# Masked attention on one core: a section's output is kept in one of two tiles and turned two sections later, in another place of the order

## The chip, the cores and the metric

The kernel runs on one core of one Trainium2 chip. The metric is the device time of one execution in microseconds (us), as the median of a few executions.

## The reference, cut to what matters

The reference is one block of a network with four parts after each other: a rotary cross attention, a quantised feed-forward, a masked cross attention with 16 heads of width 16, and a last feed-forward. Only the third part is touched:

```
def _heads(x):                       # (b, s, 256) -> (b, 16, s, 16)
    ...
q = _heads(query_states @ Wq.T + bq)     # query_states: 2 x 512 x 256
k = _heads(key_states @ Wk.T + bk)       # key_states:   2 x 1024 x 256
v = _heads(value_states @ Wv.T + bv)
scores = jnp.einsum('bhqd,bhkd->bhqk', q, k) / jnp.sqrt(jnp.float32(DH))
verse_bias = (verse_positions > 0).astype(scores.dtype)[:, None, None, :] * 2.0
pad_bias = (1.0 - attention_mask)[:, None, None, :] * -10000.0
scores = scores + verse_bias + pad_bias
probs = jax.nn.softmax(scores, axis=-1)
ctx = jnp.einsum('bhqk,bhkd->bhqd', probs, v)
```

## The kernel before

The function `attend_masked` does this part. It is cut into 16 **sections**; section n is batch n % 2 and head pair n // 2, so it is two heads with 512 queries and 1024 keys. Each section has 4 **units** (`u`), and a unit has 4 score products (`j`): two key tiles of 128 for each of the two heads. A unit is issued in two **halves**, of two score products each. In this text s0 to s15 are the 16 score products of a section and m0 to m15 the 16 products for row maxima that are issued beside them.

TensorE, VectorE and ScalarE each run a fixed order written in the code, and meet only at semaphores:

- TensorE, per score product: `score(n, u, j)` writes scores, keys on the partitions, into one of three PSUM tiles `ring`, and beside it `maximum(...)` computes scores with queries on the partitions into `wide`, for the row maxima of a section that comes one or two sections later (`maxima_of`). `wide` has four banks, and a bank is free once VectorE has reduced it (`s_red`).
- ScalarE takes each ring tile through `Exp` into `probs` (L1732).
- TensorE multiplies `probs` with the values into `acc` (`attend`, L1644) one unit later, in two halves of 256 columns. The last unit's `attend` comes as one piece of 512 columns in the first half of the next section's unit 0.
- `output_out` (ScalarE, L1718) copies the finished `acc` to the SBUF tile `out_t`. It stands behind the first two exponentials of the next section. `acc` may be written again only after it.
- `turn_output` (TensorE, L1660) multiplies four blocks of `out_t` with `fold`, which turns it so that queries are on the partitions, into a ring tile; `normalise` (VectorE, L1791 and L1793) takes a reciprocal of the denominators and multiplies, and writes `attn_rows`.
- `negate_max` (VectorE, L1774 to L1782) joins the row maxima of the next section, `turn_max` (TensorE, L1627) transposes them into a ring tile, `place_max` (ScalarE, L1712) copies them out, and two DMAs put them beside the queries; the next section's first score waits for these.

The three ring tiles are dealt by numbers. A section has 18 items: 16 scores, one turned output (`OUT_ITEM`) and one turned maximum (`NEG_ITEM`), and item i uses tile i % 3. Before writing an item, TensorE waits in `ring_free` until the reader of the item three places earlier has finished. Before the change the output is item 10 and the maximum is item 11: both are turned after each other in unit 2, between its two halves, and what is turned there is the output of section n-1. On VectorE, `negate_max(n + 1)` stands at the start of unit 2, and `normalise(n - 1)` between its two pairs of reductions.

Of the kernel before, what the change touches and what calls it, by code (L numbers as in the profile page):

```python
# [17 lines left out]
P = 128  # L18
D = 256
KC = D // P  # L20
# [1471 lines left out]
def attend_masked(nc, A, K, M, F):  # L1492
# [11 lines left out]
    with ExitStack() as ctx:  # L1504
# [5 lines left out]
        neg_t = sb("neg_t", [4, S])  # L1510
        out_t = sb("out_t", [P, S])
        fold = sb("fold", [P, 64])
# [13 lines left out]
        small = sb("small", [P, 4])  # L1526
        OUT_ITEM, NEG_ITEM = 10, 11
        later = values[:, :, :, :, :, :].rearrange("p n t h a d -> p (n t h a d)")
        second = second_queries(nc, ctx, K, M, {
            "x_norm": later[:, 0:NT * D].rearrange("p (t d) -> p t d", d=D),  # L1530
            "q": later[:, NT * D:NT * D + 2 * S].rearrange("p (i s) -> p i s", s=S),
            "w_t": out_t[:, :].rearrange("p (k o) -> p k o", k=KC),
            "x_t": slots[:, 0:4, :].rearrange("p i s -> p (i s)").rearrange("p (k t) -> p k t", k=KC),
# [5 lines left out]
        def score_item(u, j):  # L1539

            return 4 * u + j + (2 if 4 * u + j >= OUT_ITEM else 0)

        def exps_until(n, item):

            return 16 * n + item + 1 - (2 if item >= NEG_ITEM else 1 if item == OUT_ITEM else 0)

# [42 lines left out]
        def _(pe):  # L1589
            def ring_free(n, item):  # L1590

                before = item - BANKS
                if before < 0:
                    n, before = n - 1, before + ITEMS
                if n < 0:
                    pe.wait_ge(s_neg_t, 1)
                elif before == NEG_ITEM and n + 1 < SECTIONS:
                    pe.wait_ge(s_neg_t, n + 2)
                elif before == OUT_ITEM and n > 0:
                    pe.wait_ge(s_norm, n)  # L1600
                else:
                    pe.wait_ge(s_exp, exps_until(n, before))
# [48 lines left out]
            def turn_output(n):  # L1651
                pe.wait_ge(s_out_t, n + 1)
                if n + 1 < SECTIONS:
                    ring_free(n + 1, OUT_ITEM)
                else:
# [3 lines left out]
                for qt in range(QT):  # L1659
                    mm = pe.matmul(ring[OUT_ITEM % BANKS][:, qt * 64:(qt + 1) * 64], out_t[:, qt * P:(qt + 1) * P],  # L1660
                                   fold[:, :], start=True, stop=True)
# [20 lines left out]
            for n in range(SECTIONS):  # L1682
                pe.wait_ge(s_negdma, 32 * (n + 1))
                for u in range(UNITS):
# [3 lines left out]
                    for half in range(2):  # L1688
                        if u == 2 and half == 1:
                            if n > 0:  # L1690
                                turn_output(n - 1)
                            if n + 1 < SECTIONS:
                                turn_max(n + 1)
                        for j in (2 * half, 2 * half + 1):
                            score(n, u, j)
# [4 lines left out]
                        elif n > 0 and half == 0:  # L1700
                            attend(n - 1, UNITS - 1, slice(0, S))
            attend(SECTIONS - 1, UNITS - 1, slice(0, S))
            turn_output(SECTIONS - 1)

        @block.scalar
        def _(act):
# [7 lines left out]
            def output_out(n):  # L1714
                act.wait_ge(s_av, UNITS * (n + 1))
                if n > 0:
                    act.wait_ge(s_turned, n)
                act.activation(out_t[:, :], acc[:, :], ACT.Copy).then_inc(s_out_t, 1)  # L1718

# [41 lines left out]
        def _(dve):  # L1761
# [23 lines left out]
            def normalise(n):  # L1785
                b, pair = n % NB, n // NB
                turned = ring[OUT_ITEM % BANKS][:, 0:QT * 64].rearrange("p (t h c) -> p t h c", t=QT, h=2)
                dve.wait_ge(s_turned, n + 1)
# [51 lines left out]
            for n in range(SECTIONS):  # L1840
                for u in range(UNITS):
# [3 lines left out]
                    if u == 2 and n + 1 < SECTIONS:  # L1845
                        negate_max(n + 1)
                    for h in range(2):
                        if u == 2 and h == 1 and n > 0:
                            normalise(n - 1)
# [270 lines left out]
```

## Time and profile before

| | |
|---|---|
| median of 3 runs | 781.29 us (779.8 to 781.91) |
| the profiled execution | 781.04 us, its span 779.3 us |
| busy, TensorE / VectorE / ScalarE | 91% / 83% / 62% of the span |
| masked sections (first score to last normalisation) | about 549 to 742 us of the span |

The span is what the profile's records cover; the 1.7 us between it and the time of that execution lie outside of them. In the rows of the profile, PE is TensorE's matmul, PEld its weight load, DVE is VectorE and ACT is ScalarE. A TensorE instruction on 32-bit data can stand as two records; "x8" for an `attend` of four products is such a case. TensorE's ends are modelled, so the text goes by starts wherever it can.

### The profile page before, as it was taken

How to read it: one execution, taken by the hardware profiler on the slowest of the kernel's cores; microseconds unless marked ns; L12 is line 12 of the kernel's file. 1: busy time of each engine (PE TensorE's matmuls, PEld its weight loads, DVE VectorE, ACT ScalarE, POOL GpSimd, SP SyncE). 2: the span in 40 equal slices, each digit the busy share in tenths (PEclk: the TensorE clock that was granted, in tenths of full speed). 3: DMA queues.
4: the chain of work that ended last, by engine and by line, in shares of the span. 5: the costliest groups of instructions: out<-in, count | busy, mean ns of one | idle time of the engine just before them, and what ended most of it. 6: DMA issues, size and time to landing. Idle time of an engine off the chain costs nothing. (4 is left out here: it accounts for less than half of the span.)

```text
span 779.3 us, 11854 instructions
## 1 busy us (share of the span) xinstructions
PE 711.0 (91%) x4255; PEld 384.5 (49%) x4256; DVE 649.8 (83%) x1059; ACT 481.5 (62%) x763; POOL 262.5 (34%) x317
## 2 busy tenths in 40 slices
PE   3479999999999999999989977768999999999978
PEld 3455555555555555555434854433343443443354
DVE  7846998999989999998887976968899999999054
ACT  3847676767676776766653145611588788788730
POOL 2004767666666666566763200000402000000000
PEclk9879999999999999999999979857699999999999
DMA  8000000000000000000077259956122000000001
GB/s 232 1 27 14 14 29 14 15 28 28 27 7 22 14 28 15 14 13 15 1 264 231 97 70 118 115 63 169 62 43 42 2 3 2 2 2 2 1 10 54
DMA packets 29890, 37.22 MB, mean 48 GB/s; under 512 B 7121, under 2 KB 20481, under 8 KB 29833
## 3 DMA queue, kind: packets, MB, share of 16 engines
q1 hardware_dynamic: 27556, 36.01, 19.8%
q10 hardware_dynamic: 2276, 0.46, 0.4%
q8 instruction: 34, 0.56, 0.3%
q14 instruction: 24, 0.19, 0.1%
HBM read 24.90 MB, written 11.04 MB: 46 GB/s over the span
## 5 line engine op out<-in xcount | busy, mean ns | idle before, releaser
L803 POOL TENSOR_TENSOR rot_pair_sum<-rot_probs 128x256 f32<-128x256 f32 x256 | 232.8, 942 | 170.0 <-DVE rot_probs L870 170.0
L1766 DVE TENSOR_REDUCE msk_half_max<-msk_wide 128x1 f32<-128x512 f32 x256 | 158.9, 683 | 12.0 <-PE msk_wide L1609 11.6
L1732 ACT ACTIVATE msk_probs<-msk_ring 128x512 f32<-128x512 f32 x256 | 136.9, 596 | 22.0 <-PE msk_ring L1618 20.3
L734 ACT ACTIVATE rot_probs<-rot_scores 128x1024 f32<-128x1024 f32 x128 | 124.2, 1025 | 35.9 <-PE rot_scores L577 29.9
L591 PE MATMUL rot_acc<-rot_probs,rot_values 128*64 128x512 f32 x512 | 123.2, 602 | 0.0
L870 DVE TENSOR_SCALAR rot_probs<-rot_probs 128x1024 f32<-128x1024 f32 x128 | 101.0, 800 | 13.5 <-ACT rot_probs L734 13.4
L1609 PE MATMUL msk_wide<-mk_keys,mq_queries 50*128 50x512 f32 x256 | 100.7, 484 | 3.4 <-DVE msk_half_max L1766 1.8
L1618 PE MATMUL msk_ring<-mq_queries,mk_keys 52*128 52x512 f32 x256 | 96.5, 458 | 5.0 <-ACT msk_probs L1732 4.8
L707 ACT ACTIVATE rot_swapped<-rot_proj 32x512 f32<-32x512 f32 x128 | 72.2, 564 | 34.8 <-PE rot_proj L545 33.4
L1644 PE MATMUL msk_acc<-msk_probs,kept_values 128*32 128x256 f32 (+1 forms) x896 | 79.7, 428 | 0.4 <-ACT msk_probs L1732 0.4
L1618 PEld LDWEIGHTS msk_ring<-mq_queries,mk_keys 52*128 52x128 f32 x256 | 41.3, 190 | 63.3 <-ACT msk_probs L1732 38.4
L591 PEld LDWEIGHTS rot_acc<-rot_probs,rot_values 128*64 128x64 f32 x512 | 32.3, 136 | 63.2 <-issue 55.7
L890 DVE RECIPROCAL rot_rden<-rot_den 128x256 f32<-128x256 f32 x32 | 55.8, 1747 | 4.2 <-PE rot_den L602 4.2
L577 PE MATMUL rot_scores<-rot_q_hi,rot_k_hi 64*128 64x512 f32 x256 | 57.5, 445 | 0.1
L882 DVE TENSOR_TENSOR rot_total<-rot_total,rot_pair_sum 128x1024 f32<-128x1024 f32 x32 | 49.1, 1533 | 9.3 <-POOL rot_pair_sum L803 9.3
L577 PE MATMUL rot_scores<-rot_q_lo,rot_k_hi 64*128 64x512 f32 x256 | 50.6, 391 | 0.0
L577 PE MATMUL rot_scores<-rot_q_hi,rot_k_lo 64*128 64x512 f32 x256 | 50.1, 388 | 0.0
L1609 PEld LDWEIGHTS msk_wide<-mk_keys,mq_queries 50*128 50x128 f32 x256 | 43.2, 196 | 11.8 <-DVE msk_half_max L1766 9.0
L577 PEld LDWEIGHTS rot_scores<-rot_q_hi,rot_k_hi 64*128 64x128 f32 x256 | 23.9, 183 | 37.7 <-issue 31.7
L1644 PEld LDWEIGHTS msk_acc<-msk_probs,kept_values 128*32 128x32 f32 x896 | 17.7, 108 | 39.5 <-ACT msk_probs L1732 21.5
L545 PE MATMUL rot_proj<-early_ctxT_hi,rot_w_hi 128*128 128x512 f32 x64 | 23.9, 456 | 8.5 <-DVE rot_w_lo L826 7.4
L565 PE MATMUL rot_den<-rot_wv_hi,early_ctxT_hi 128*128 128x256 f32 x128 | 29.1, 309 | 2.5 <-ACT rot_values L718 2.5
(277 smaller groups left out, 1117.3 us busy)
## 6 DMA issues: line engine op xcount, KB each, us to landing
mk_keys<-scratch_keys_hi SPq DMA_DIRECT2D x8, 512.0 KB
scratch_attended_t<-rot_out_t SPq DMA_DIRECT2D x14, 256.0 KB, 2.0
prep_ctx_rows<-in_ctx SPq DMA_DIRECT2D x2, 1024.0 KB, 8.2
early_ctxT_hi<-scratch_attended_t SPq DMA_DIRECT2D x1, 2048.0 KB, 10.2
scratch_keys_hi<-early_latT_hi SPq DMA_DIRECT2D x8, 256.0 KB, 2.9
scratch_keys_lo<-early_latT_lo SPq DMA_DIRECT2D x8, 256.0 KB, 4.4
mk_keys<-scratch_keys_lo SPq DMA_DIRECT2D x4, 512.0 KB
early_ctxT_lo<-scratch_attended_t SPq DMA_DIRECT2D x1, 1536.0 KB, 13.5
```

What stands on the lines that cost most here:

```text
L577: mm = pe.matmul(scores[kt % 2][:, h * S:(h + 1) * S], k[b][rows, at], q[b][rows, :], start=i == 0, stop=i == len(parts) - 1)
L591: mm = pe.matmul(acc[rows, :], slot[:, kt % 2, n // NB % 2, rows], probs[kt % 4][:, h * S:(h + 1) * S], start=kt == 0, stop=kt == KT - 1)
L707: last = act.activation(swapped[dst, :], proj[src, :], ACT.Copy)
L734: act.activation(probs[kt % 4][:, :], scores[kt % 2][:, :], ACT.Exp, scale=DH0 ** -0.5) \
L803: last = pool.tensor_tensor(pair_sums[PAIR_SLOT[g]][:, at], first[:, at], second[:, at], ALU.add)
L870: dve.tensor_scalar(slot[:, :], slot[:, :], EXP_HI, EXP_LO, ALU.min, ALU.max).then_inc(s_clip, 1)
L890: dve.reciprocal(rden[:, half], den[:, half]).then_inc(s_rden, 1)
L1609: pe.matmul(wide[h][:, half * S:(half + 1) * S], queries[n % NB][rows, n // NB, qt * P:(qt + 1) * P], keys[n % NB][rows, n // NB, half * S ...
L1618: pe.matmul(ring[item % BANKS][:, :], keys[n % NB][rows, n // NB, kt * P:(kt + 1) * P], queries[n % NB][rows, n // NB, :], start=True, sto ...
L1644: mm = pe.matmul(acc[at:at + 32, cols], values[:, n, 2 * u + part, h, :, :].rearrange("p a d -> p (a d)"), probs[(4 * unit + j) % SLOTS][: ...
L1732: act.activation(probs[(4 * unit + j) % SLOTS][:, :], ring[score_item(u, j) % BANKS][:, :], ACT.Exp) \
L1766: dve.tensor_reduce(half_max[n % 2][:, qt, h, half:half + 1], wide[h][:, half * S:(half + 1) * S], AX.X, ALU.max).then_inc(s_red, 1)
```

## The change

There are two `out_t` tiles; the second is the tile `w_rows`, whose weights have been used by then. Section n writes tile n % 2. The output is no longer turned in unit 2 of the next section but in unit 0 of the section after that, in the half that has no `attend`, after s3 and its maximum. It is ring item 4 now, so that s4 to s9 are items 5 to 10. `normalise(n - 2)` stands ahead of VectorE's reductions of unit 1. The last but one output is turned in section 15 in the place where the maximum is turned in other sections.

```diff
-        out_t = sb("out_t", [P, S])
+        out_t = [sb("out_t", [P, S])[:, :], M["w_rows"][:, :, :].rearrange("p o i -> p (o i)")]
-        OUT_ITEM, NEG_ITEM = 10, 11
+        OUT_ITEM, NEG_ITEM = 4, 11
         def score_item(u, j):
-            return 4 * u + j + (2 if 4 * u + j >= OUT_ITEM else 0)
+            return 4 * u + j + (1 if u >= 1 else 0) + (1 if 4 * u + j >= 10 else 0)
         def exps_until(n, item):
-            return 16 * n + item + 1 - (2 if item >= NEG_ITEM else 1 if item == OUT_ITEM else 0)
+            return 16 * n + item + 1 - (2 if item >= NEG_ITEM else 1 if item >= OUT_ITEM else 0)
+        def turned_item(n):
+            return NEG_ITEM if n == SECTIONS - 2 else OUT_ITEM
...
                 elif before == NEG_ITEM and n + 1 < SECTIONS:
                     pe.wait_ge(s_neg_t, n + 2)
-                elif before == OUT_ITEM and n > 0:
+                elif before == NEG_ITEM:
                     pe.wait_ge(s_norm, n)
+                elif before == OUT_ITEM and n > 1:
+                    pe.wait_ge(s_norm, n - 1)
...
             def turn_output(n):
                 pe.wait_ge(s_out_t, n + 1)
                 if n + 1 < SECTIONS:
-                    ring_free(n + 1, OUT_ITEM)
+                    ring_free(min(n + 2, SECTIONS - 1), turned_item(n))
...
                         if u == 2 and half == 1:
-                            if n > 0:
-                                turn_output(n - 1)
                             if n + 1 < SECTIONS:
                                 turn_max(n + 1)
+                            else:
+                                turn_output(n - 1)
...
                         elif n > 0 and half == 0:
                             attend(n - 1, UNITS - 1, slice(0, S))
+                        elif n > 1:
+                            turn_output(n - 2)
...
             def output_out(n):
                 act.wait_ge(s_av, UNITS * (n + 1))
-                if n > 0:
-                    act.wait_ge(s_turned, n)
-                act.activation(out_t[:, :], acc[:, :], ACT.Copy).then_inc(s_out_t, 1)
+                if n > 1:
+                    act.wait_ge(s_turned, n - 1)
+                act.activation(out_t[n % 2][:, :], acc[:, :], ACT.Copy).then_inc(s_out_t, 1)
...
                     if u == 2 and n + 1 < SECTIONS:
                         negate_max(n + 1)
+                    if u == 1 and n > 1:
+                        normalise(n - 2)
                     for h in range(2):
-                        if u == 2 and h == 1 and n > 0:
+                        if u == 2 and h == 1 and n == SECTIONS - 1:
                             normalise(n - 1)
```

The order on TensorE at unit 0 and 1 of a middle section, before the change, from s2 to the first `attend` of the section, with the semaphores that a row waits for (L1618 is a score, L1609 a maximum, L1644 `attend`):

```order
L1618 MATMUL msk_ring<-mq_queries,mk_keys 128x512 [waits msk_exp]
L1609 MATMUL msk_wide<-mk_keys,mq_queries 128x512 [waits msk_red]
L1618 MATMUL msk_ring<-mq_queries,mk_keys 128x512 [waits msk_exp]
L1609 MATMUL msk_wide<-mk_keys,mq_queries 128x512 [waits msk_red]
L1618 MATMUL msk_ring<-mq_queries,mk_keys 128x512 [waits msk_exp]
L1609 MATMUL msk_wide<-mk_keys,mq_queries 128x512 [waits msk_red]
L1618 MATMUL msk_ring<-mq_queries,mk_keys 128x512 [waits msk_exp]
L1609 MATMUL msk_wide<-mk_keys,mq_queries 128x512 [waits msk_red]
L1644 MATMUL msk_acc<-msk_probs,kept_values 32x256 [waits msk_out_t,msk_values,msk_exp]
```

These are s2, s3, s4 and s5, each with its maximum. The same place of the changed kernel, up to s6 (L1625 is a score there, L1616 a maximum, L1667 `turn_output`, L1651 `attend`):

```order
L1625 MATMUL msk_ring<-mq_queries,mk_keys 128x512 [waits msk_exp]
L1616 MATMUL msk_wide<-mk_keys,mq_queries 128x512 [waits msk_red]
L1667 MATMUL msk_ring<-msk_fold,mk_w_rows 128x64 [waits msk_exp,msk_out_t]
L1667 MATMUL msk_ring<-msk_fold,mk_w_rows 128x64 x3
L1625 MATMUL msk_ring<-mq_queries,mk_keys 128x512 [waits msk_exp]
L1616 MATMUL msk_wide<-mk_keys,mq_queries 128x512 [waits msk_red]
L1625 MATMUL msk_ring<-mq_queries,mk_keys 128x512 [waits msk_exp]
L1616 MATMUL msk_wide<-mk_keys,mq_queries 128x512 [waits msk_red]
L1651 MATMUL msk_acc<-msk_probs,kept_values 32x256 [waits msk_out_t,msk_values,msk_exp]
L1651 MATMUL msk_acc<-msk_probs,kept_values 32x256 x3
L1625 MATMUL msk_ring<-mq_queries,mk_keys 128x512 [waits msk_norm]
```

The four products of the turned output have come in between s3 and s4, and the wait for its normalisation stands at s6.

The order on TensorE in unit 2 before the change, from the turned output to s11:

```order
L1660 MATMUL msk_ring<-msk_fold,msk_out_t 128x64 [waits msk_exp,msk_out_t]
L1660 MATMUL msk_ring<-msk_fold,msk_out_t 128x64 x3
L1627 MATMUL msk_ring<-kept_ident,msk_neg 4x128 [waits msk_exp,msk_neg]
L1627 MATMUL msk_ring<-kept_ident,msk_neg 4x128 x3
L1618 MATMUL msk_ring<-mq_queries,mk_keys 128x512 [waits msk_exp]
L1609 MATMUL msk_wide<-mk_keys,mq_queries 128x512 [waits msk_red]
L1618 MATMUL msk_ring<-mq_queries,mk_keys 128x512 [waits msk_norm]
```

The same place of the changed kernel, from the `attend` ahead of it (L1634 is `turn_max`):

```order
L1651 MATMUL msk_acc<-msk_probs,kept_values 32x256 [waits msk_exp]
L1651 MATMUL msk_acc<-msk_probs,kept_values 32x256 x3
L1634 MATMUL msk_ring<-kept_ident,msk_neg 4x128 [waits msk_exp,msk_neg]
L1634 MATMUL msk_ring<-kept_ident,msk_neg 4x128 x3
L1625 MATMUL msk_ring<-mq_queries,mk_keys 128x512 [waits msk_exp]
L1616 MATMUL msk_wide<-mk_keys,mq_queries 128x512 [waits msk_red]
L1625 MATMUL msk_ring<-mq_queries,mk_keys 128x512 [waits msk_exp]
```

Nothing stands between the `attend` and the transposes that wait for the negated maxima. VectorE's order in a middle section before the change, from one `negate_max` to the next:

```order
L1766 TENSOR_REDUCE msk_half_max<-msk_wide 128x1 x2
L1791 RECIPROCAL msk_rden<-msk_ring 128x8
L1793 TENSOR_TENSOR kept_attn_rows<-msk_ring,msk_rden 128x4x32
L1766 TENSOR_REDUCE msk_half_max<-msk_wide 128x1 x14
L1774 TENSOR_TENSOR msk_row_max<-msk_half_max 128x8
L1779 TENSOR_SCALAR msk_neg<-msk_row_max 128x8
L1782 SCALAR_TENSOR_TENSOR msk_neg<-msk_row_max,msk_neg 128x8
```

And in the changed kernel (L1775 is a reduction, L1800 and L1802 `normalise`, L1783 to L1791 `negate_max`):

```order
L1775 TENSOR_REDUCE msk_half_max<-msk_wide 128x1 x12
L1800 RECIPROCAL msk_rden<-msk_ring 128x8
L1802 TENSOR_TENSOR kept_attn_rows<-msk_ring,msk_rden 128x4x32
L1775 TENSOR_REDUCE msk_half_max<-msk_wide 128x1 x4
L1783 TENSOR_TENSOR msk_row_max<-msk_half_max 128x8
L1788 TENSOR_SCALAR msk_neg<-msk_row_max 128x8
L1791 SCALAR_TENSOR_TENSOR msk_neg<-msk_row_max,msk_neg 128x8
```

The normalisation has moved from 14 reductions ahead of the next negation to 4 ahead of it.

## Rows read from the trace of the kernel before

**Rows 1.** The page: busy time of each engine over the whole span.

```profile
PE 711.0 (91%) x4255; PEld 384.5 (49%) x4256; DVE 649.8 (83%) x1059; ACT 481.5 (62%) x763; POOL 262.5 (34%) x317
```

**Rows 2.** Windows: twelve whole sections together; busy time, clock, DMA share, GB/s.

```profile
581.53:721.63 140.10, 136.43 (x1203) 57.99 (x1199) 131.16 (x260) 114.29 (x217) 5.97 (x9) 1.00 0.04 8
```

**Rows 3.** Timeline of PE in one middle section: start, us, engine, line.

```profile
645.80 1.06 PE L1644 MATMUL msk_acc<-msk_probs,kept_values 128*32 128x512 f32 x8
646.80 0.50 PE L1618 MATMUL msk_ring<-mq_queries,mk_keys 52*128 52x512 f32 x1
...
647.14 0.39 PE L1618 MATMUL msk_ring<-mq_queries,mk_keys 52*128 52x512 f32 x1
...
647.37 0.40 PE L1618 MATMUL msk_ring<-mq_queries,mk_keys 52*128 52x512 f32 x1
648.08 0.50 PE L1618 MATMUL msk_ring<-mq_queries,mk_keys 52*128 52x512 f32 x1 [0.30 <-ACT msk_probs L1732]
...
648.56 0.64 PE L1644 MATMUL msk_acc<-msk_probs,kept_values 128*32 128x256 f32 x8
649.13 0.49 PE L1618 MATMUL msk_ring<-mq_queries,mk_keys 52*128 52x512 f32 x1
...
651.60 1.10 PE L1660 MATMUL msk_ring<-msk_fold,msk_out_t 128*128 128x64 f32 x8
652.54 0.60 PE L1627 MATMUL msk_ring<-kept_ident,msk_neg 128*4 128x128 f32 x4
653.08 0.49 PE L1618 MATMUL msk_ring<-mq_queries,mk_keys 52*128 52x512 f32 x1
```

**Rows 4.** Timeline of ACT at the same place.

```profile
646.93 0.60 ACT L1718 ACTIVATE msk_out_t<-msk_acc 128x512 f32<-128x512 f32 x1
647.43 2.06 ACT L1732 ACTIVATE msk_probs<-msk_ring 128x512 f32<-128x512 f32 x4
```

**Rows 5.** Waits from 470 to 735 us: us in total, times, longest us.

```profile
PE msk_ring L1618 <- ACT msk_probs L1732: 4.8, 15, 0.5
```

**Rows 6.** Timeline of DVE at the same place as rows 3.

```profile
647.37 3.68 DVE L1766 TENSOR_REDUCE msk_half_max<-msk_wide 128x1 f32<-128x512 f32 x6 [0.37 <-PE msk_wide L1609]
...
651.50 0.17 DVE L1782 SCALAR_TENSOR_TENSOR msk_neg<-msk_row_max,msk_neg 128x8 fp32r<-128x8 f32 x1
...
652.78 0.20 DVE L1791 RECIPROCAL msk_rden<-msk_ring 128x8 f32<-128x8 f32 x1
```

**Rows 7.** The page: the costliest group; busy, mean ns of one, idle before.

```profile
L1766 DVE TENSOR_REDUCE msk_half_max<-msk_wide 128x1 f32<-128x512 f32 x256 | 158.9, 683 | 12.0 <-PE msk_wide L1609 11.6
```

**Rows 8.** Timeline of PE in section 15.

```profile
728.47 0.73 PE L1618 MATMUL msk_ring<-mq_queries,mk_keys 52*128 52x512 f32 x3
729.74 0.50 PE L1618 MATMUL msk_ring<-mq_queries,mk_keys 52*128 52x512 f32 x1 [0.55 <-ACT msk_probs L1732]
...
733.26 1.10 PE L1660 MATMUL msk_ring<-msk_fold,msk_out_t 128*128 128x64 f32 x8
...
734.99 0.50 PE L1618 MATMUL msk_ring<-mq_queries,mk_keys 52*128 52x512 f32 x1 [0.20 <-DVE kept_attn_rows L1793]
735.41 0.64 PE L1644 MATMUL msk_acc<-msk_probs,kept_values 128*32 128x256 f32 x8
```

**Rows 9.** Timeline of DVE in section 15.

```profile
734.40 0.21 DVE L1791 RECIPROCAL msk_rden<-msk_ring 128x8 f32<-128x8 f32 x1 [11.10 <-PE msk_ring L1660]
734.64 0.29 DVE L1793 TENSOR_TENSOR kept_attn_rows<-msk_ring,msk_rden 128x128 f32<-128x128 f32 x1
```

**Rows 10.** Timeline of PE in section 1: s2, and s10.

```profile
565.05 0.49 PE L1618 MATMUL msk_ring<-mq_queries,mk_keys 52*128 52x512 f32 x1
...
571.33 0.50 PE L1618 MATMUL msk_ring<-mq_queries,mk_keys 52*128 52x512 f32 x1
```

**Rows 11.** Windows of 5 us in sections 0 and 1, as rows 2.

```profile
550.00:555.00 5.00, 5.00 (x23) 2.62 (x21) 4.74 (x9) 3.36 (x7) 4.73 (x10) 0.50 0.31 106
555.00:560.00 5.00, 5.00 (x30) 1.74 (x28) 3.03 (x7) 2.56 (x5) 4.44 (x9) 0.50 0.00 0
560.00:565.00 5.00, 5.00 (x48) 1.52 (x44) 4.79 (x8) 4.27 (x8) 0.00 (x0) 0.97 0.01 2
```

More of the change, by code:

```diff
@@ L1531, in attend_masked @@
             "q": later[:, NT * D:NT * D + 2 * S].rearrange("p (i s) -> p i s", s=S),
-            "w_t": out_t[:, :].rearrange("p (k o) -> p k o", k=KC),
+            "w_t": out_t[0][:, :].rearrange("p (k o) -> p k o", k=KC),
             "x_t": slots[:, 0:4, :].rearrange("p i s -> p (i s)").rearrange("p (k t) -> p k t", k=KC),
@@ L1659, in turn_output @@
                 for qt in range(QT):
-                    mm = pe.matmul(ring[OUT_ITEM % BANKS][:, qt * 64:(qt + 1) * 64], out_t[:, qt * P:(qt + 1) * P],
+                    mm = pe.matmul(ring[turned_item(n) % BANKS][:, qt * 64:(qt + 1) * 64], out_t[n % 2][:, qt * P:(qt + 1) * P],
                                    fold[:, :], start=True, stop=True)
@@ L1786, in normalise @@
                 b, pair = n % NB, n // NB
-                turned = ring[OUT_ITEM % BANKS][:, 0:QT * 64].rearrange("p (t h c) -> p t h c", t=QT, h=2)
+                turned = ring[turned_item(n) % BANKS][:, 0:QT * 64].rearrange("p (t h c) -> p t h c", t=QT, h=2)
                 dve.wait_ge(s_turned, n + 1)
```

## The prediction, made before the changed kernel ran

> **What bounds the kernel now.** I read the page first: TensorE is busy for 91% of the span, VectorE for 83%, ScalarE for 62% [rows 1]. That is an average over four parts, so the second view is a window over twelve whole sections of the masked part, where the change is. There TensorE is busy for 136.43 of 140.10 us and VectorE for 131.16 [rows 2]: both are close to full, a section takes 140.10 / 12 = 11.67 us, and the clock is granted at 1.00, the 2.4 GHz level. A gain can only come from holes of TensorE, and VectorE must have room for it.
>
> The holes are in the timeline of one section. I put 0 at the start of s2, 646.80. TensorE reaches s3 at 0.34 and s4 at 0.57. The next pair would follow 0.23 later, but s5 starts at 1.28, with "ACT msk_probs" behind it [rows 3]. The reason is on ScalarE: `output_out` stands ahead of the third exponential, which runs from 647.43; four in 2.06 us with 0.60 for one start 0.49 apart [rows 4], so it ends near 648.03, and s5 starts at 648.08. The list of waits has 15 of this kind in the part, up to 0.5 us long [rows 5]: one in each section. So s5 is 0.48 us late, once per section. Then come the turned output at 4.80, the turned maximum at 5.74 and s10 at 6.28 [rows 3], and the next s2 at 11.67.
>
> On VectorE the reduction of m2 starts at 0.57. Six reductions take 3.68 us, one takes 0.683 [rows 6, 7], so they start (3.68 - 0.68) / 5 = 0.60 apart. The negation ends at 651.67, which is 4.87 [rows 6]. TensorE needs it at 5.74: the turned output, 0.94 us from 651.60 to 652.54, stands ahead of the transposes and hides 0.87 us of slack.
>
> **The change part by part.** The number of instructions and of DMAs is the same. `output_out` and `place_max` keep their places on ScalarE; the two DMAs of the maxima stay behind `place_max`, and move with it. The second tile removes no wait that costs anything now: `output_out` waited for a turn that was over most of a section before. It makes the later turn possible. What counts is the order, so I lay the changed section out with the same durations.
>
> *TensorE alone, middle sections.* s2 at 0, s3 at 0.34, the turned output one pair later, at 0.67 (a pair ahead of another kind of product takes 0.33 where the next pair takes 0.23; the mid-section pairs with their `attend`, 649.13 to 651.60, make 2 x 1.235 us [rows 3], of which 0.57 is the `attend`, 648.56 to 649.13). It takes 0.94: s4 at 1.61, s5 at 1.94, the first `attend` at 2.27. Its waits: the ring tile needs exponential 1, which is over before `output_out` starts at 0.13; s4 needs exponential 2, over near 1.23; s5 needs exponential 3, over near 1.72 (0.49 later) [rows 4]. None is late. Before, the `attend` stood at 1.76, so this half costs 0.51 more and removes 0.94 later. From the `attend` to unit 2's turn is 3.04 (648.56 to 651.60), so the transposes could start at 5.31, s10 0.54 later at 5.85, and s2 of the next section another 5.39 later (11.67 - 6.28), at 11.24. TensorE alone would save 0.43 us a section.
>
> *The moved normalisation.* It now stands ahead of the reductions of unit 1. It waits for the turned output: in section 15, where VectorE was idle, the reciprocal starts at 734.40 after a turn at 733.26, 1.14 later [rows 8, 9]. Here that is 0.67 + 1.14 = 1.81, and VectorE has its first two reductions behind it at 0.57 + 1.20 = 1.77: a wait of 0.04. It takes 0.23 to the multiplication and 0.29 for that [rows 9], less 0.08 by which neighbours overlap, as the reductions do (0.683 - 0.60): the third reduction starts at 2.25. Before, from the third reduction to the end of the negation there were 4.87 - 1.77 = 3.10. So the negation ends at 5.35, where it was 4.87. Queued behind the normalisation are just these reductions and the negation. s6 waits for the normalisation too: that ends at 1.81 + 0.52 = 2.33 and s6 would start at 2.27 + 0.57 = 2.84. Half a microsecond is left.
>
> *Where the stall goes.* TensorE is ready for the transposes at 5.31 and the negation ends at 5.35. The cover of 0.94 is gone, and this is what is late next. The handover is not shown for this pair. From below: s11 in section 15 starts at 734.99, 0.06 after VectorE's multiplication ended at 734.93 [rows 8, 9]. That gives 5.41. From above: a product that starts right after a wait has its weights to load in the open; s5 to the `attend` is 0.48 where a pair takes 0.33 [rows 3], so 0.15 more, 5.56. I take 5.50, nearer to the upper end, because the maxima are themselves the weights of the transposes. So s10 stands at 6.04 and the next s2 at 11.43: **0.24 us saved a section**, between 0.18 and 0.33 by these two ends.
>
> *The sum.*
> - Sections 2 to 13: 12 x 0.24 = 2.9 us.
> - Section 14 still turns a maximum: s10 at 6.04 for 6.28, 0.24.
> - Section 1 turns nothing now, but keeps the empty item. s4 then waits for exponential 2 and starts at 1.28, s5 for exponential 3, at 1.77, the `attend` at 2.25. VectorE reduces m6 at 2.25 + 0.57 + 0.57 = 3.39 and negates by 3.39 + 3.10 - 1.20 = 5.29. TensorE is ready at 2.25 + 3.04 = 5.29; with the same 0.15, s10 is at 5.98 where it was 6.28 [rows 10]: 0.30.
> - Section 15 turns two. The turn in unit 0 puts the `attend` at 2.27 for 1.76 as above, so the second turn starts 0.51 later, at 733.77. But s11 no longer waits for a normalisation: s10 at 734.71, s11 at 735.04, `attend` at 735.37 for 735.41 [rows 8]. 0.04.
> - Section 0: its TensorE is at half the clock and VectorE is the later one; s4 and s5 each move by under 0.2 us behind exponentials, nothing else follows. 0.
>
> Together 3.5 us. The profiled execution had 781.04 us, its span 779.3; with 3.5 less it would have 777.5. The median of the runs is 781.29, 0.25 above it; against it the forecast is **777.8 us**, 0.45% faster.
>
> **The rivals.**
>
> *TensorE alone sets the pace.* If the negation comes in time, by a quicker handover or because the six reductions run a little closer, the period is 11.24 and the gain 0.43 x 13 + 0.30 + 0.04 = 5.9 us: 775.4. For it: the negation misses by only 0.04 before the handover. Against it: a handover costs at least the 0.06 of section 15. Chance 0.2.
>
> *The wait at s5 turns into one of the same size at the transposes.* If reductions and turn drift apart by 0.15 to 0.2 us more than laid out, under 2.3 us are left, 779.8 for a remainder of 1.5. The chain from m2 to the negation has eight links, each read only to 0.05 us. The measurement can't tell under 0.3% (2.3 us) from no change. Chance 0.2.
>
> *Slower: VectorE's chain outgrows TensorE's.* The place is the chain m2, two reductions, normalisation, four reductions, negation. Each further 0.1 us there costs 1.4 us in all; once it ends 0.24 us later than forecast, nothing is left, and beyond that every section is longer than before. It would be so if the reductions didn't overlap in this order: six starts 0.08 later each is 0.5 us, a period of 11.9 and 3.6 us more than before, 784.9. Against it: six do run in 3.68 us where one takes 0.683 [rows 6, 7]. Chance 0.05.
>
> The Trainium skill has a rule that says this: "VectorE: DVE Perf Modes", "The DRAIN you can't avoid", has the next VectorE operation start only when the pipeline of the one ahead is empty. By that rule the sum would be 784.9; by the rows it is 777.8. The trace doesn't agree with it for these reductions, since they start 0.08 us before the record of the one ahead ends.
>
> *The clock.* TensorE runs at 0.50 of full clock from 550 to 560 us, with no hole in its records, and is at 0.97 in the next 5 us [rows 11]. The empty ring item in section 0 makes it wait a little more there. If that put off the rise, each us of it would cost half a us, and from 7 us on the gain is gone. Against it: m3 and m4 fill TensorE while s4 and s5 wait. Chance 0.03, at 782 or more.
>
> *The wait at s5 stays and the turned output is only added ahead of it.* That would need exponential 3 to end after 1.94, and it ends near 1.72. I count it with the second rival.
>
> **How the numbers follow.** The forecast has 0.52, TensorE alone 0.2, no measurable change 0.2, slower 0.05 + 0.03. Faster: 0.52 + 0.2 = 0.72; same 0.2; slower 0.08. The range reaches from the case of TensorE alone, 775.2, into the case of no measurable change, up to 779.7: the slower cases and part of that one stay outside, together under 2 in 10.
>
> **What would show it in the changed profile.** The wait of s5 for ScalarE is gone from sections 2 to 15, and stands at s4 and s5 in section 1. The turned output starts 0.67 after s2, the reciprocal 1.14 after that. The weight load of the transposes has a wait with VectorE's negation behind it, 0.1 to 0.3 us in each section. The period is 11.43 us: 11.24 would mean TensorE alone, 11.6 the second rival. I would be wrong if s6 waited for the normalisation, if the period were over 11.6, or if the clock rose later than 560 us.

## The result

The changed kernel takes **775.19 us** (median of 4 runs, 774.68 to 775.32) where the kernel before takes 780.63 (median of 4): ratio 0.9926 [0.9901, 0.9952]. It is faster, as forecast, but by 5.4 us and not by the forecast 3.5, and 775.19 lies 0.01 us below the low end of the range. Run twice more, the changed kernel had ratios of 0.993 [0.9898, 0.9963] and 0.9945 [0.9929, 0.9961].

The profiled execution took 774.68 us, its span 772.9. The page shows the same work as [rows 1]; only the span is shorter:

```profile
PE 710.8 (92%) x4256; PEld 380.7 (49%) x4256; DVE 650.2 (84%) x1059; ACT 482.7 (62%) x763; POOL 262.5 (34%) x317
```

The window over sections 2 to 13, the answer to [rows 2] (columns: start and end, length, then busy time and records of PE, PEld, DVE, ACT and POOL, the granted clock, the DMA share, GB/s):

```profile
575.09:711.29 136.20, 136.20 (x1202) 56.57 (x1200) 131.50 (x260) 115.41 (x218) 5.97 (x9) 1.00 0.06 10
```

A section takes 136.20 / 12 = 11.35 us for 11.67. TensorE's records have no hole left: 136.20 of 136.20 us, where 3.67 us were free before.

PE in one middle section, from s2, the answer to [rows 3]. L1625 is a score, L1667 the turned output, L1634 the turned maximum, L1651 an `attend`:

```profile
642.54 0.50 PE L1625 MATMUL msk_ring<-mq_queries,mk_keys 52*128 52x512 f32 x1
...
643.21 1.10 PE L1667 MATMUL msk_ring<-msk_fold,msk_out_t 128*128 128x64 f32 x8
644.24 0.49 PE L1625 MATMUL msk_ring<-mq_queries,mk_keys 52*128 52x512 f32 x1
...
644.91 0.64 PE L1651 MATMUL msk_acc<-msk_probs,kept_values 128*32 128x256 f32 x8
...
648.01 0.60 PE L1634 MATMUL msk_ring<-kept_ident,msk_neg 128*4 128x128 f32 x4
648.53 0.50 PE L1625 MATMUL msk_ring<-mq_queries,mk_keys 52*128 52x512 f32 x1
...
653.89 0.49 PE L1625 MATMUL msk_ring<-mq_queries,mk_keys 52*128 52x512 f32 x1
```

And DVE at the same place, for [rows 6] (L1800 and L1802 are `normalise`, L1791 is the end of `negate_max`):

```profile
643.12 1.29 DVE L1775 TENSOR_REDUCE msk_half_max<-msk_wide 128x1 f32<-128x512 f32 x2 [0.37 <-PE msk_wide L1616]
644.35 0.21 DVE L1800 RECIPROCAL msk_rden<-msk_ring 128x8 f32<-128x8 f32 x1
644.59 0.29 DVE L1802 TENSOR_TENSOR kept_attn_rows<-msk_ring,msk_rden 128x128 f32<-128x128 f32 x1
644.81 2.53 DVE L1775 TENSOR_REDUCE msk_half_max<-msk_wide 128x1 f32<-128x512 f32 x4
...
647.78 0.17 DVE L1791 SCALAR_TENSOR_TENSOR msk_neg<-msk_row_max,msk_neg 128x8 fp32r<-128x8 f32 x1
```

In this section no record of PE has a wait. The wait is in the list of waits from 470 to 735 us, at the weight load, with VectorE's negation behind it, once per section. Its 0.47 us each (7.0 / 15) are the whole idle time of the weight load, most of which lies under the running `attend`; TensorE lost only the 0.06 us worked out below. s5's wait of [rows 5] is one single one, in section 1:

```profile
PE msk_ring L1625 <- ACT msk_probs L1741: 0.5, 1, 0.5
...
PEld msk_ring L1634 <- DVE msk_neg L1791: 7.0, 15, 0.5
```

**Where the 6.4 us of the two spans are.** From the first score of section 0 to the last turned output the profile before has 191.42 us, the one after 186.02: 5.40 less. I cut the part at the 512-column `attend` of each section:

| | before | after | difference | forecast |
|---|---|---|---|---|
| first score to section 1's `attend` | 14.81 | 13.95 | -0.86 | 0 |
| section 1 | 11.68 | 11.17 | -0.51 | -0.30 |
| sections 2 to 13 | 140.08 | 136.21 | -3.87 | -2.9 |
| section 14 | 11.65 | 11.35 | -0.30 | -0.24 |
| section 15 | 11.41 | 11.55 | +0.14 | -0.04 |

The other 1 us (549.25 and 548.30, where the first score starts) lies ahead of the touched part. Without the first line the sections give 4.54 us, 0.58% of the time (a ratio of 0.9942), which all three intervals contain.

The first line is the clock. The rows for [rows 11]:

```profile
550.00:555.00 5.00, 5.00 (x28) 1.75 (x25) 4.74 (x9) 3.31 (x7) 4.93 (x10) 0.50 0.18 61
555.00:560.00 5.00, 5.00 (x40) 1.86 (x40) 3.74 (x9) 2.92 (x6) 3.60 (x9) 0.77 0.00 1
```

It rose within 555 to 560 us and not after 560. Is that an effect of the change, or chance? And which step of a middle section gave 0.32 us for 0.24? The experiments are about these two questions.

### The profile page after: what moved, and what is told of

The parts are those of the page before. It is cut to its first block and busy times, and to the rows that moved or that the text cites. A ratio compares the mean times of both kernels' runs of the same rounds, so it can differ in the third digit from the quotient of the medians.

```text
span 772.9 us, 11854 instructions
## 1 busy us (share of the span) xinstructions
PE 710.8 (92%) x4256; PEld 380.7 (49%) x4256; DVE 650.2 (84%) x1059; ACT 482.7 (62%) x763; POOL 262.5 (34%) x317
## 5 line engine op out<-in xcount | busy, mean ns | idle before, releaser
L1775 DVE TENSOR_REDUCE msk_half_max<-msk_wide 128x1 f32<-128x512 f32 x256 | 159.8, 683 | 5.5 <-PE msk_wide L1616 5.0
L1616 PE MATMUL msk_wide<-mk_keys,mq_queries 50*128 50x512 f32 x256 | 99.9, 478 | 2.3 <-DVE msk_half_max L1775 1.8
L1625 PE MATMUL msk_ring<-mq_queries,mk_keys 52*128 52x512 f32 x256 | 96.0, 454 | 0.5 <-ACT msk_probs L1741 0.5
L1651 PE MATMUL msk_acc<-msk_probs,kept_values 128*32 128x256 f32 (+1 forms) x896 | 79.7, 428 | 0.4 <-ACT msk_probs L1741 0.4
L1625 PEld LDWEIGHTS msk_ring<-mq_queries,mk_keys 52*128 52x128 f32 x256 | 39.2, 189 | 52.3 <-ACT msk_probs L1741 25.8
L1616 PEld LDWEIGHTS msk_wide<-mk_keys,mq_queries 50*128 50x128 f32 x256 | 41.1, 195 | 10.4 <-DVE msk_half_max L1775 9.0
L1651 PEld LDWEIGHTS msk_acc<-msk_probs,kept_values 128*32 128x32 f32 x896 | 17.7, 108 | 41.9 <-issue 24.2
```

The costliest lines, as they stand in the source:

```text
L1616: pe.matmul(wide[h][:, half * S:(half + 1) * S], queries[n % NB][rows, n // NB, qt * P:(qt + 1) * P], keys[n % NB][rows, n // NB, half * S ...
L1625: pe.matmul(ring[item % BANKS][:, :], keys[n % NB][rows, n // NB, kt * P:(kt + 1) * P], queries[n % NB][rows, n // NB, :], start=True, sto ...
L1651: mm = pe.matmul(acc[at:at + 32, cols], values[:, n, 2 * u + part, h, :, :].rearrange("p a d -> p (a d)"), probs[(4 * unit + j) % SLOTS][: ...
L1775: dve.tensor_reduce(half_max[n % 2][:, qt, h, half:half + 1], wide[h][:, half * S:(half + 1) * S], AX.X, ALU.max).then_inc(s_red, 1)
```

## The experiments

The first two are the same two kernels again.

> The kernel before once more, one profile. Theory A: the 0.86 us that the changed kernel gained between the first score of section 0 and the last attend piece in section 1 (14.81 us in the profile of before, 13.95 after) come from where in section 0 the clock rises, and that point differs from one execution to the next whatever the kernel. Then this profile can show any value between about 13.5 and 15.5 us. Theory B: the new ring numbers in section 0 move the rise. Then this one reads 14.8 us again, within 0.1. The section period in the middle is 11.67 us in both.

> The changed kernel once more, for a narrower ratio and a second profile. Period of the middle sections 11.35 us and turned maxima 0.06 us behind the end of the negation in both theories. Without any share of the clock the masked part gives 0.32 x 12 + 0.51 + 0.30 - 0.14 = 4.5 us, a ratio of 0.9942; with 0.86 us of the clock in every execution 0.9931. Theory A: first score to last attend piece differs from 13.95. Theory B: 13.95 again.

before_again: 783.14 us in its one run. after_again: 776.92 us, median of 12 (775.04 to 783.32), against 781.46 for before, median of 23 (778.27 to 789.34). From the first score to section 1's `attend` they took 13.87 and 15.02 us: the other way round than in the first pair. A section took 11.67 and 11.34 again.

**The clock's rise: before_wait0 and before_third.** In before_wait0, section 0 of the kernel before gets the waits of the changed one (s4 and s5 each wait for one exponential more):

```diff
+                if n == 0 and u == 1 and j < 2:
+                    pe.wait_ge(s_exp, 3 + j)
```

> The kernel before, with s4 of section 0 waiting for exponential 2 and s5 for exponential 3, as the new ring numbers make them wait; nothing else is changed. Theory B: the clock rises as in the changed kernel and the stretch from the first score to the attend piece in section 1 is about 13.95 us. Theory A: no tie to the kernel; the stretch lies anywhere in 13.5 to 15.5, like that of before_again. Period 11.67 us in both.

> The kernel before, a third profile, for the point where the clock rises. Theory A: the stretch from the first score of section 0 to the attend piece in section 1 differs from the other profiles of this kernel by several tenths of a us. Theory B: 14.8 us within 0.1.

before_wait0: 784.67 us, first score to `attend` 14.03; before_third: 780.04 us, 15.19. All nine profiles with the order of before (those below too, whose section 0 is the same) showed 14.81, 13.87, 15.19, 14.03, 14.84, 14.83, 14.64, 13.87 and 14.83; the nine with the changed order 13.95, 15.02, 14.76, 14.9, 13.95, 13.94, 13.85, 13.84 and 14.88. Both kernels show the short and the long time: the orders span 13.87 to 15.19 and 13.84 to 15.02, with means of 14.55 and 14.34. So 0.86 us between two single executions needs no change of the kernel. A shift of 0.2 us in the mean, with this scatter, nine profiles of each can neither show nor exclude.

**VectorE's chain in the changed kernel: norm_late.** ScalarE copies the turned tile to SBUF behind exponential 3, and `normalise` reads the copy ahead of unit 3, behind the negation:

```diff
+            def copy_turned(n):
+                act.wait_ge(s_turned, n + 1)
...
+                act.activation(copied[:, :], ring[OUT_ITEM % BANKS][:, 0:QT * 64], ACT.Copy).then_inc(s_copied, 1)
...
-                    if u == 1 and n > 1:
-                        normalise(n - 2)
```

> The changed kernel, but ScalarE copies the turned tile to SBUF behind exponential 3 (where it is idle for 0.58 us) and VectorE normalises from there in unit 3, behind the negation. Theory 1: VectorE's chain m2 to negation is 0.06 us too long for TensorE and the rest of the period is TensorE's own. Then the negation ends about 0.45 us ahead of TensorE, the turned maxima have no wait left, and the period is 11.29: 0.8 us less than the changed kernel. Theory 2: the chain of VectorE holds the whole section and its removal frees more, a period near 11.1 or under. If the copy on ScalarE delays exponential 4, the wait for exponentials comes back at s7 and the period is above 11.35.

775.81 us, median of 12, ratio 0.9924 [0.9893, 0.9955]; a section 11.35: unchanged, where both theories had expected a shorter one. DVE in one section (its s2 stands at 643.23):

```profile
645.50 2.52 DVE L1785 TENSOR_REDUCE msk_half_max<-msk_wide 128x1 f32<-128x512 f32 x4 [0.42 <-PE msk_wide L1618]
...
648.46 0.17 DVE L1801 SCALAR_TENSOR_TENSOR msk_neg<-msk_row_max,msk_neg 128x8 fp32r<-128x8 f32 x1
```

Without the normalisation VectorE waits 0.42 us for m4, and the negation ends at 648.63, 5.40 after s2, where it was 5.41. So the moved normalisation costs nothing: it sits in a wait that the moved turned output makes, since m4 now comes a turn later. VectorE's chain does not start from m2. It hangs on TensorE's products of unit 1: in the changed kernel m4's product starts at 644.25 and its reduction 0.56 later, m6's at 645.48 and its reduction 0.57 later, and m2's was 0.57 too. Section 1, which turns nothing and normalises nothing, shows the wait for m6 openly (its product starts at 566.02):

```profile
566.59 1.29 DVE L1775 TENSOR_REDUCE msk_half_max<-msk_wide 128x1 f32<-128x512 f32 x2 [0.21 <-PE msk_wide L1616]
```

From s6 to the end of the negation it is 2.47 us in section 1 and in the middle section, and from s6 until TensorE is ready for the transposes 2.47 as well. That is why the two come level.

**Work added on VectorE: add_chain_after, add_behind_after, add_chain_before.** One reciprocal of 128x32 per section (0.34 us), in the first ahead of the negation, in the second behind it, in the third ahead of the negation in the kernel before:

```diff
+                dve.reciprocal(spare[:, :], K["ones"][:, 0:32]).then_inc(s_spare, 1)
```

> The changed kernel with one more VectorE operation in each section from 2 on: a reciprocal of 128x32 into a spare tile, about 0.35 us and 0.27 net of the overlap, right behind the moved normalisation, so ahead of the negation. Theory 1: the negation is what TensorE waits for, so the period grows by the whole 0.27, to 11.62. Rival, TensorE alone sets the pace: there would be some room and the period stays at 11.35 to 11.45.

> The same operation behind the negation, where VectorE waits 0.37 us for TensorE later in the section. Theory 1: place matters, not the load of VectorE; the period stays at 11.35. Rival, VectorE is full: the period grows by 0.27 here too.

> The kernel before with the same operation at the same place in unit 1. The turned output stands ahead of the transposes there and leaves 0.87 us, so the period stays at 11.67 if that cover is what the change took away. If the chain mattered before, it grows to 11.94.

add_chain_after: 777.96 us, a section 11.49 (0.14 more), between the two expectations. Its negation ends at 650.12 and the transposes start at 650.17, 0.05 behind: here VectorE is the later one, TensorE is ready 0.16 earlier.

```profile
649.95 0.17 DVE L1793 SCALAR_TENSOR_TENSOR msk_neg<-msk_row_max,msk_neg 128x8 fp32r<-128x8 f32 x1
...
650.17 0.60 PE L1636 MATMUL msk_ring<-kept_ident,msk_neg 128*4 128x128 f32 x4
```

The reduction of m4 starts 2.52 after s2 where it was 2.27, so the reciprocal pushed it by 0.25; but the four reductions then ran in 2.41 us instead of 2.53, since they no longer waited for their products, and the negation ends 5.55 after s2 for 5.41:

```profile
647.09 2.41 DVE L1777 TENSOR_REDUCE msk_half_max<-msk_wide 128x1 f32<-128x512 f32 x4
```

So 0.14 came through, and VectorE alone had about 0.1 us to spare ahead of m6. add_behind_after: 776.08 us, a section 11.355: behind the negation it is free.

add_chain_before missed: 786.8 us (in this execution and in that of quarter_before the clock also fell at the end of the part, see the last section, so their times say less than their sections), a section 11.87, 0.20 *more*, where I had expected nothing, since the negation seemed to have 0.87 us of slack. The place is one product later than I had looked. Here are DVE and PE of the kernel before (PE: L1618 is s10, then s11):

```profile
651.58 1.28 DVE L1766 TENSOR_REDUCE msk_half_max<-msk_wide 128x1 f32<-128x512 f32 x2
...
653.01 0.29 DVE L1793 TENSOR_TENSOR kept_attn_rows<-msk_ring,msk_rden 128x128 f32<-128x128 f32 x1
```

```profile
653.41 0.44 PE L1618 MATMUL msk_ring<-mq_queries,mk_keys 52*128 52x512 f32 x1
```

Behind the negation VectorE has two reductions and `normalise`, and s11 waits for `normalise` (its ring tile). That ends at 653.30 and, with a handover of 0.05, lets s11 start at 653.35; TensorE comes by itself at 653.41. The slack was 0.06 us, not 0.87, and no list of waits shows it, because nobody waited.

**TensorE's work cut: quarter_before, quarter_after.** For the outputs of sections 1 to 14 only one of the four products that turn them is issued (three quarters of their attention rows are left out: the block is used four times). It takes 0.7 us a section off TensorE at that place.

```diff
-                for qt in range(QT):
+                for qt in range(QT if n in (0, SECTIONS - 1) else 1):
```

> The kernel before with one of the four products of the turned output in sections 2 to 15; the other three quarters of the attention rows of those sections are left out (the first quarter is written four times). In unit 2 the turn costs TensorE its length: three products of 0.235 us less, the period falls by 0.7 to about 10.97, if VectorE (10.7 us a section) lets it. Rival, the turn hides behind waits: the period falls by less than 0.3.

> The changed kernel with one of four products of the turned output, as in quarter_before, and three quarters of the attention rows left out. Theory: in unit 0 the turn fills a hole that is there anyway, since s4 and s5 have to wait for exponentials 2 and 3 (1.28 and 1.77 us after s2, attend at 2.25 instead of 2.37). Taking 0.7 us of work away then gives back 0.1 to 0.2 us, period 11.15 to 11.25. Rival, the turn costs its length there as well and the gain is only from the wait at s5: the period falls by 0.7 to 10.65, or to VectorE's 10.7.

quarter_before missed: 786.54 us, a section 11.674, nothing gained. PE and, below it, DVE:

```profile
651.82 0.50 PE L1618 MATMUL msk_ring<-mq_queries,mk_keys 52*128 52x512 f32 x1
...
652.76 0.49 PE L1618 MATMUL msk_ring<-mq_queries,mk_keys 52*128 52x512 f32 x1 [0.45 <-DVE kept_attn_rows L1796]
```

```profile
650.91 0.17 DVE L1782 SCALAR_TENSOR_TENSOR msk_neg<-msk_row_max,msk_neg 128x8 fp32r<-128x8 f32 x1
...
652.42 0.29 DVE L1796 TENSOR_TENSOR kept_attn_rows<-msk_ring,msk_rden 128x128 f32<-128x128 f32 x1
```

s10 comes 0.68 us earlier (5.60 after s2 for 6.28) and s11 waits the time away, until 0.05 after `normalise`. quarter_after: 775.78 us, a section 11.24, 0.11 less, as expected; s4 then waits 0.18 us for ScalarE's exponential. TensorE would be ready for the transposes at 5.23 after s2 and the negation ends at 5.30, with the four reductions running without a wait: in the changed kernel VectorE's own pace is the next limit, and it is near.

The Trainium skill says of the engine with the highest occupancy "Optimize this engine first" ("Perfetto Trace Analysis", "Identifying the Most-Contended Engine"), and warns against matmul busy time as the measure of TensorE's headroom. In the kernel before TensorE was busy for 97% of these sections and VectorE for 94% [rows 2]. Taking 6% of TensorE's time away gave nothing; the next runs take VectorE's chain out of its way.

**The two limits apart: before_copy, quarter_before_copy.** If two chains were tied before, removing one alone gives almost nothing, and after that TensorE's work counts in full. before_copy is the kernel before with the copy of norm_late: s11 waits for ScalarE's copy, `normalise` stands ahead of unit 3.

```diff
-                    pe.wait_ge(s_norm, n)
+                    pe.wait_ge(s_copied, n)
...
+                    if u == 3 and n > 0:
+                        normalise(n - 1)
```

quarter_before_copy adds the quarter (the same rows left out).

> The kernel before, but ScalarE copies the turned tile out of PSUM in unit 2, and VectorE normalises from that copy in unit 3, so that s11 no longer waits for the normalised rows. Theory of two tied limits (TensorE's path with its hole at s5, and VectorE's chain that ends at s11's wait): one limit is gone, the other stays, so a middle section falls only from 11.67 to about 11.63 us. Rival (VectorE's chain alone was the limit): it falls to 11.4 or below. Rival (s11's wait cost nothing): 11.67 as before.

> before_copy with one of the four products of each kept turn, so that three quarters of the attention rows are left out and TensorE has 0.7 us less to do in unit 2. Theory of two tied limits: the 0.7 us, which gave nothing in quarter_before, now show: a middle section takes 10.95 to 11.05 us. Rival (the next limit is another chain of VectorE or ScalarE in the unit): it stays at 11.4 or above.

before_copy: 778.63 us, a section 11.63. quarter_before_copy: 772.09 us, a section 10.96. (That is what most sections take; some single ones are up to 0.2 us longer, so that the means of the twelve are 11.65 and 11.00.) Both as the theory has it. The hole at s5 is all that is left in before_copy, and s11 to the next `attend` is 0.32 for 0.37 (653.41 to 653.78 before), the 0.04 gained:

```profile
646.10 0.50 PE L1620 MATMUL msk_ring<-mq_queries,mk_keys 52*128 52x512 f32 x1 [0.31 <-ACT msk_probs L1740]
...
651.43 0.39 PE L1620 MATMUL msk_ring<-mq_queries,mk_keys 52*128 52x512 f32 x1
...
651.75 0.62 PE L1646 MATMUL msk_acc<-msk_probs,kept_values 128*32 128x256 f32 x5
```

The two edits alone gave 0 and 0.04; together 0.71 (by the means 0.03 and 0.68).

**The end of the part: before_fill15, after_fill15.** Section 15 has no maxima, and TensorE's records have holes there. In some executions the clock falls about there (last section). Both kernels issue its 16 maxima again, unread:

```diff
+                            elif n == SECTIONS - 1:
...
+                                pe.matmul(wide[half][:, j % 2 * S:(j % 2 + 1) * S],
```

> The kernel before, with a product of the kind of the maxima beside each score of section 15 (its result goes to the idle wide tiles and is not read). They run beside the scores as in every other section and cost nothing there. Theory C: in some executions of this kernel the clock falls to 0.50 in section 15 and costs 4.5 us up to the end of the program (19.8 instead of 18.1 us from the last turned maximum to the last turned output, 2.9 instead of 2.0 to the next part, 38.6 instead of 36.6 after it), because TensorE does less there. Then with these products fewer executions lie over 781 (13 of 23 before), and the median falls from about 781 to 779 or 780. Rival: the fall has nothing to do with how much TensorE does in section 15; the times spread as those of before.

> The changed kernel with the same products in section 15. Theory C: its section 15 has lost the hole at s5 and never showed the fall within it in six profiles of kernels of this order, only a shorter one at the end in two; the products take the rest, the median falls by up to 1 us to about 776 and the few executions over 778 (3 of 12) go. Rival: no difference to the changed kernel, 776.9 and the same spread.

before_fill15: 780.6 us, median of 12, ratio 0.9983 [0.9961, 1.0006]; after_fill15: 775.33, median of 6, ratio 0.9909 [0.9878, 0.994]. Of before_fill15's executions 6 of 12 lie over 781 us, of before's 12 of 17. The clock fell in neither profile, but it didn't in before_third either. That is no proof; see the last section.

**Is there a better version? late_fill, after_third.** norm_late and the fill together, against the changed kernel on the same chip:

> The changed kernel with VectorE's normalisation moved behind the maxima's wait in unit 1 (as in norm_late) and the fill of section 15 (as in after_fill15). From norm_late and after_fill15, which each kept 11.35 us for a middle section: 11.35 again, and a time within 0.3% of the changed kernel, near 775.3 us. Rival (the two add up): 774.5 or lower.

> The changed kernel once more, on the same chip and in the same call as late_fill. Middle section 11.35 us, median 775 to 777 us by whether the clock dips in section 15; ratio to the kernel before 0.990 to 0.995. Theory A (the clock's rise in section 0 varies with the execution, not with the kernel): from first score to section 1's wide product 13.8 to 15.2 us.

late_fill: 775.88 us, ratio 0.9939 [0.9924, 0.9955], a section 11.36; after_third: 775.95, 0.9945 [0.9929, 0.9961], a section 11.35. No difference. None of the versions tried that compute everything is measurably faster than the changed kernel.

## Why the prediction was right in its kind and too small

The waits moved as laid out. The step that failed is the last one ahead of the transposes, the handover from the negation, put at 0.15 us where the runs show 0.06; with smaller errors beside it a section saved 0.32 us for 0.24. Times from s2, which is 0 (642.54 in the profile after).

- **s5's wait goes, the turned output is done ahead of it**: right. s4 and s5 wait for nothing outside section 1, where they start 1.27 and 1.76 after s2 (1.28 and 1.77 forecast).
- **The turned output takes 0.94**: too small. It starts at 0.67 as forecast, but s4 follows 1.03 later, at 1.70. 0.94 is what it takes ahead of the transposes; ahead of a score it already took 1.03 in the trace of before, in section 15 (from 733.26 [rows 8] to the s10 below), and I took the other. TensorE is ready for the transposes at 5.41, not 5.31 (its last `attend` starts 4.83 after s2 and takes 0.57).

```profile
734.29 0.49 PE L1618 MATMUL msk_ring<-mq_queries,mk_keys 52*128 52x512 f32 x1
```

- **Normalisation at 1.81, third reduction at 2.25**: 1.81 and 2.27. Right as times. That VectorE's chain sets the negation from there on was wrong: m4 and m6, delayed by the same turned output, would not have let their reductions start earlier (norm_late). The negation ends at 5.41 (5.35 forecast), 2.47 after s6.
- **The stall moves to the transposes**: right; 0.06 behind the negation, at 5.47 (5.50 forecast). **The handover of 0.15 was the mis-sized term.** I chose 0.15 over the 0.06 of section 15 because the maxima are themselves the weights. The changed kernel, norm_late and add_chain_after show 0.05 to 0.06 in every section, and in add_chain_after TensorE had been ready for 0.16 us before the negation ended: the load of these weights adds nothing that can be seen. s10 then follows 0.52 later (0.54), and s2 5.36 later (5.39).
- The sum of these: 0.06 later negation, 0.09 shorter handover, 0.02 and 0.03 shorter rest: 0.08 more saved, 0.32 for 0.24 a section. Times 12, and 0.06 more in section 14, that is 1.0 us of the missing 1.9 (5.40 for 3.5 in the two profiles). Section 1 saved 0.51 for 0.30: its negation ends at 568.49, 5.24 after s2 (5.29), the transposes start at 568.54 and s10 at 5.82 (5.98), by the same handover. Section 15 lost 0.14 where 0.04 was to be saved: it has two turned outputs ahead of scores, each 1.03 to 1.04 for 0.94. The last two cancel (0.21 more, 0.18 less). The other 0.9 us of the two profiles is where the clock rose, which both kernels show either way.
- **The median** of 775.19 is 2.6 us below 777.8, and more than half of that is luck. 1.0 us is the mis-sized terms. 0.66 us is the kernel before, whose median had been 781.29 and became 780.63 with a fourth execution. The last 0.9 us is what the medians differ by (5.44) beyond what the sections save (4.54); the later ratios, 0.993 and 0.9945, have less of it.
- **"TensorE alone sets the pace", 775.4**: the time came out there, but not its reason. Its period was 11.24, and its condition was a negation that comes in time. TensorE is ready at 5.41 and the negation ends at 5.41: both are counted from s6, so the two are level, and the transposes wait the handover out.
- **Slower, by reductions that don't overlap**: no. Four reductions ran in 2.53 us, so they start (2.53 - 0.68) / 3 = 0.62 apart, and in add_chain_after 0.58. The Trainium skill's rule that was weighed ("VectorE: DVE Perf Modes", "The DRAIN you can't avoid") would, taken as the prediction took it, have them at least 0.68 apart. The trace doesn't agree with that reading; the same section adds that a next operation which is not held starts earlier, and these do.
- **What the prediction hadn't seen**: it read 0.87 us of slack for VectorE at the transposes, and so took s5's hole for the only thing to gain. By quarter_before and before_copy, TensorE could gain no more than 0.06 us ahead of s11 unless s11's wait for `normalise` was moved as well (no run filled s5's hole alone; this is read from s11's slack). The change does that too, by putting the normalisation and its wait (now at s6, which starts at 2.94, 0.6 after the normalisation ends) elsewhere. The forecast laid out the whole new order and so had this in it without naming it.

## What to carry to other kernels

Before costing a change to a wait, follow the other engine's chain beyond the place where it meets the critical one: slack is the smallest distance at any later meeting, and two limits a few hundredths of a microsecond apart make each single repair look worthless. Ask as well whether the other engine's chain is itself waiting for the engine at hand: then work on it that fits into the wait is free, and taking it away gives nothing. To size such a change, lay the whole new period out from rows, and take each duration with the same successor as it will have (the turned output took 0.94 us ahead of transposes and 1.03 ahead of a score). When a gain of half a per cent is judged from one profile of each kernel, take off first what the granted clock shows at either end.

## What the runs showed of the hardware

**A handover from VectorE to TensorE** took 0.05 to 0.06 us from the end of VectorE's record to the start of the product, with weights that VectorE had just written (in each section of the changed kernel, of norm_late and of add_chain_after) as well as for a ring tile it had read (s11 in quarter_before: 652.71 to 652.76).

**The clock's rise and fall vary between executions of one kernel.** TensorE enters the part at 0.50, and by where it rises the stretch from the first score to section 1's `attend` took 13.8 to 15.2 us, in kernels of either order. In four of nine profiles with the order of before (before_again, before_wait0, add_chain_before, quarter_before) the clock fell again around section 15, in quarter_before_copy only for a moment behind it; before_again:

```profile
735.00:740.00 5.00, 4.28 (x23) 1.13 (x20) 0.00 (x0) 1.82 (x4) 0.00 (x0) 0.50 0.00 0
740.00:745.00 5.00, 4.11 (x19) 3.95 (x20) 0.50 (x2) 0.95 (x2) 0.00 (x0) 0.50 0.12 29
745.00:750.00 5.00, 5.00 (x23) 4.27 (x21) 1.46 (x4) 3.88 (x6) 0.00 (x0) 0.73 0.03 5
```

From the transposes in section 14 to the end this execution took 61.3 us where the first profile took 56.7: 4.6 us, as much as the change is worth. In three of nine profiles with the changed order (after_again, after_third, quarter_after) there was a shorter dip, 1.2 to 1.3 us; after_again:

```profile
735.00:740.00 5.00, 4.11 (x23) 4.00 (x24) 0.50 (x2) 1.57 (x3) 0.00 (x0) 0.70 0.14 34
```

The first profile of the same kernel had 1.00 there, with TensorE as busy before it. Whether the changed order makes the long fall rarer stays open: nine profiles of each are too few to say, and filling section 15 with products gave 0.9983 [0.9961, 1.0006], an interval that holds no change at all.
